# Attention stage: keys and values from one product, and the routing steps of VectorE rearranged

## The diff under test

Keys and values come out of one product: the weights of keys and values stand side by side, so that the product has the keys in partitions 0 to 63 and the values, turned, in 64 to 127. ScalarE copies the keys twice (once for each half of the partitions) and the values once, and TensorE turns the values with two transposes in the next pair. On VectorE the routing is rearranged: raw logits, keys and a scratch row stand in unused columns of a bank of PSUM; the one-hot rows are written once, as float16, and counted from there; the place in an expert's region comes ready from the product of the counts; two casts fall together with reductions; and the shifts of both layer norms are made by GpSimd. Some steps stand at other pairs than before.

```diff
-        c_wq, c_wkk, c_wvv, c_wo, c_bias = carve(region_ac, [2048, 256, 256, 2048, HEADS * KEYS])
+        c_wq, c_wkv, c_vT, c_wo, c_bias = carve(region_ac, [2048, 256, SEQ, 2048, HEADS * KEYS])
         c_wq = c_wq.rearrange("p (k n) -> p k n", k=KD)
-        c_wkk = c_wkk.rearrange("p (k n) -> p k n", k=KD)
-        c_wvv = c_wvv.rearrange("p (k n) -> p k n", k=KD)
+        c_wkv = c_wkv.rearrange("p (k n) -> p k n", k=KD)
...
+        route_raw, route_key, route_tmp = (psH[:, 0, a:a + 32] for a in (400, 432, 464))
...
-        keys_x = psX[:, 0:SEQ]
-        values_x = psX[:, SEQ:512].rearrange("p (i n) -> p i n", i=QT)
+        keys_values_x = psX[:, 0:SEQ]
+        values_x = psX[:, SEQ:SEQ + QT * DH].rearrange("p (i n) -> p i n", i=QT)
...
+                pe.wait_ge(C.kvT_ready, 3 * b + 2)
...
         def pe_kv(pe, b, odd):
             pe.wait_ge(C.xnT_ready, 2 * b + 2)
             for k in range(KD):
-                pe.matmul(keys_x, c_wkk[:, k, :], c_xnT[:, odd, k, :],
-                          start=(k == 0), stop=(k == KD - 1))
+                last = pe.matmul(keys_values_x, c_wkv[:, k, :], c_xnT[:, odd, k, :],
+                                 start=(k == 0), stop=(k == KD - 1))
+            last.then_inc(C.kv_mm, 1)
+
+        def pe_v_turn(pe, b):
+            pe.wait_ge(C.kvT_ready, 3 * b + 3)
             for i in range(QT):
-                for k in range(KD):
-                    last = pe.matmul(values_x[:, i, :], c_xnT[:, odd, k, i * P:(i + 1) * P], c_wvv[:, k, :],
-                                     start=(k == 0), stop=(k == KD - 1))
-            last.then_inc(C.kv_mm, 1)
+                last = pe.transpose(values_x[:, i, :], c_vT[DH:P, i * P:(i + 1) * P], ident[DH:P, DH:P])
+            last.then_inc(C.v_turned, 1)
...
-            own, earlier = oh16[:, 32 * b:32 * b + 32], prev16[:, :].unsqueeze(1).to_broadcast([P, QT, 16])
-            pe.matmul(bank[:, 0:32], before16[:, :], own, start=True, stop=False, skip_group_check=True)
-            pe.matmul(bank[:, 16:32], ones16[:, :], own[:, 0:16], start=False, stop=False, skip_group_check=True)
-            last = pe.matmul(bank[:, 0:32].rearrange("p (i e) -> p i e", i=QT), ones16[:, :], earlier, start=False, stop=True,
-                             skip_group_check=True)
+            hot = d_hot[:, b % 2, :]
+            earlier, own = hot[:, 0:16], [hot[:, 16 + 32 * c:48 + 32 * c] for c in range(2)]
+            pe.matmul(bank[:, 0:32], before16[:, :], own[0], start=True, stop=False, skip_group_check=True)
+            pe.matmul(bank[:, 0:32], before16[:, :], own[1], start=False, stop=False, skip_group_check=True)
+            for c in range(2):
+                pe.matmul(bank[:, 16:32], ones16[:, :], own[c][:, 0:16], start=False, stop=False, skip_group_check=True)
+            last = pe.matmul(bank[:, 0:32].rearrange("p (i e) -> p i e", i=QT), ones16[:, :],
+                             earlier.unsqueeze(1).to_broadcast([P, QT, 16]), start=False, stop=True, skip_group_check=True)
             if b == BATCH - 1:
-                pe.matmul(bank[:, 32:48], ones16[:, :], prev16[:, :], start=False, stop=False, skip_group_check=True)
-                pe.matmul(bank[:, 32:48], ones16[:, :], own[:, 0:16], start=False, stop=False, skip_group_check=True)
-                last = pe.matmul(bank[:, 32:48], ones16[:, :], own[:, 16:32], start=False, stop=True, skip_group_check=True)
+                pe.matmul(bank[:, 32:48], ones16[:, :], earlier, start=False, stop=False, skip_group_check=True)
+                for c in range(2):
+                    for i in range(QT):
+                        last = pe.matmul(bank[:, 32:48], ones16[:, :], own[c][:, 16 * i:16 * i + 16], start=False, stop=(c + i == 2),
+                                         skip_group_check=True)
             last.then_inc(D.prefix_done, 1)
...
+                    pe_z_counts(pe, b - 3, route_key)
...
+                    pe_z_logits(pe, b - 2, route_raw)
...
+                if j == 6 and not last:
+                    pe_v_turn(pe, b + 1)
...
-        def act_k(act, b):
+        def act_kv(act, b):
             act.wait_ge(C.kv_mm, b + 1)
             wait(act, C.s_mm, 8 * b)
-            nc.scalar.copy(c_kT[:, 1:KEYS1].rearrange("p (i b k) -> p i b k", i=QT, b=4),
-                           keys_x.rearrange("p (i k b) -> p i b k", i=QT, b=4)).then_inc(C.kT_ready, 1)
+            for half in (slice(0, DH), slice(DH, P)):
+                nc.scalar.copy(c_kT[half, 1:KEYS1].rearrange("p (i b k) -> p i b k", i=QT, b=4),
+                               keys_values_x[0:DH, :].rearrange("p (i k b) -> p i b k", i=QT, b=4)).then_inc(C.kvT_ready, 1)
+            wait(act, C.v_turned, b)
+            nc.scalar.copy(c_vT[DH:P, :], keys_values_x[DH:P, :]).then_inc(C.kvT_ready, 1)
...
-        def dve_row_shift(dve, b):
-
-            dve.wait_ge(C.rstd_done, b + 1)
-            nc.vector.scalar_tensor_tensor(out=in_shift[:, :], in0=in_mv[:, :, 0:1].rearrange("p i o -> p (i o)"), scalar=-1.0,
-                                           in1=in_rstd[:, :], op0=ALU.mult, op1=ALU.mult).then_inc(C.in_shifted, 1)
-
         def dve_v(dve, b):
 
 
-            dve.wait_ge(C.kv_mm, b + 1)
-            dve.wait_ge(C.kT_ready, b + 1)
+            dve.wait_ge(C.v_turned, b + 1)
             wait(dve, C.pv_mm, 8 * (b - 1))
-            nc.vector.scalar_tensor_tensor(out=c_v[:, b % 2, :, :], in0=values_x[:, :, 0:DH], scalar=1.0,
+            nc.vector.scalar_tensor_tensor(out=c_v[:, b % 2, :, :], in0=values_x, scalar=1.0,
...
-        def dve_key(dve, b, bank):
-            dve.wait_ge(D.logits_done, b + 1)
-            dve_settled(dve)
-            logits = bank[:, 0:32].rearrange("p (i e) -> p i e", i=QT)
-            settling(nc.vector.tensor_copy(t_raw, logits))
-            nc.vector.tensor_tensor(t_key, logits, d_eb[:, :].unsqueeze(1).to_broadcast([P, QT, 16]), ALU.add).then_inc(D.psx_read, 1)
-
+        class RouteHome:
+
+            def __init__(self, raw, key, tmp):
+                self.raw, self.key, self.tmp = (a.rearrange("p (i e) -> p i e", i=QT) for a in (raw, key, tmp))
+
+        in_psum = RouteHome(route_raw, route_key, route_tmp)
+        in_sbuf = RouteHome(t_raw, t_key, t_tmp[:, 0:32])
         t_work = t_tmp.rearrange("p (c i e) -> p c i e", c=2, i=QT)
+
+        def hot_of(b):
+            return d_hot[:, b % 2, 16:80].rearrange("p (c i e) -> p c i e", c=2, i=QT)
 
         def per_row(ap):
             return ap.unsqueeze(2).to_broadcast([P, QT, 16])
 
-        def dve_best(dve, b, c):
-
-
-            top, tmp, rank = t_top[:, 2 * c:2 * c + 2], t_work[:, 0, :, :], rank8[:, 0:16].unsqueeze(1).to_broadcast([P, QT, 16])
+        def dve_key(dve, b, bank, home):
+            dve.wait_ge(D.logits_done, b + 1)
+            dve_settled(dve)
+            logits = bank[:, 0:32].rearrange("p (i e) -> p i e", i=QT)
+            if home is in_sbuf:
+                settling(nc.vector.tensor_copy(home.raw, logits))
+            nc.vector.tensor_tensor(home.key, logits, d_eb[:, :].unsqueeze(1).to_broadcast([P, QT, 16]), ALU.add).then_inc(D.psx_read, 1)
+
+        def dve_best(dve, b, c, home):
+
+
+            top, rank = t_top[:, 2 * c:2 * c + 2], rank8[:, 0:16].unsqueeze(1).to_broadcast([P, QT, 16])
             dve.wait_ge(D.psx_read, 2 * b + 1)
             dve_settled(dve)
-            settling(nc.vector.tensor_reduce(top, t_key, AX_X, ALU.max))
-            dve_settled(dve)
-            settling(nc.vector.tensor_tensor(tmp, t_key, per_row(top), ALU.is_equal))
-            dve_settled(dve)
-            settling(nc.vector.tensor_tensor(tmp, tmp, rank, ALU.mult))
-
-        def dve_onehot(dve, b, c):
-            tmp, den = t_work[:, 0, :, :], t_den[:, 0:2]
-            dve_settled(dve)
-            settling(nc.vector.tensor_reduce(den, tmp, AX_X, ALU.max))
-            dve_settled(dve)
-            settling(nc.vector.tensor_tensor(t_oh[:, c, :, :], tmp, per_row(den), ALU.is_equal))
+            settling(nc.vector.tensor_reduce(top, home.key, AX_X, ALU.max))
+            dve_settled(dve)
+            settling(nc.vector.tensor_tensor(home.tmp, home.key, per_row(top), ALU.is_equal))
+            dve_settled(dve)
+            settling(nc.vector.tensor_tensor(home.tmp, home.tmp, rank, ALU.mult))
+
+        def dve_onehot(dve, b, c, home):
+            den, hot = t_den[:, 0:2], hot_of(b)[:, c, :, :]
+            dve_settled(dve)
+            settling(nc.vector.tensor_reduce(den, home.tmp, AX_X, ALU.max))
             dve_settled(dve)
             if c == 0:
-                settling(nc.vector.scalar_tensor_tensor(out=t_key, in0=t_oh[:, 0, :, :], scalar=LOWEST, in1=t_key,
+                settling(nc.vector.tensor_tensor(hot, home.tmp, per_row(den), ALU.is_equal))
+                dve_settled(dve)
+                settling(nc.vector.scalar_tensor_tensor(out=home.key, in0=hot, scalar=LOWEST, in1=home.key,
                                                         op0=ALU.mult, op1=ALU.add))
```

(183 more changed lines are left out.)

15 lines of the change are left out of this document (1 added, 14 removed).

## The computation

```python
# attention (called with BATCH 8, N = 256, DIM = 256, H = 16, DH = 64)
xn = layernorm(x, g_in)
q = (xn @ Wq).reshape(b, n, H, DH).transpose(0, 2, 1, 3) * scale
kv = xn @ Wkv                      # one key and one value of 64 for all 16 heads
k, v = kv[..., :DH], kv[..., DH:]
k = concat([null key, k]); v = concat([null value, v])
sim = einsum('bhid,bjd->bhij', q, k) + bias      # then causal mask and key mask
out = einsum('bhij,bjd->bhid', softmax(sim), v) @ Wo
z = layernorm(out, g_out)

# the mixture of experts that takes z: E = 16, TOP_K = 2
logits = z @ gate_w.T
_, topk_idx = top_k(logits + expert_bias, TOP_K)
topk_w = take_along_axis(sigmoid(logits), topk_idx)     # and normalised
...
x = x + ffn(z)
```

## Baseline

| | |
|---|---|
| median of 3 runs | 790.69 us (789.55 to 794.36) |
| profiled execution, its own time | 792.98 us |
| its span | 791.2 us |
| mean granted TensorE clock | 0.95 |
| busy share: TensorE, VectorE, ScalarE, GpSimd | 89%, 60%, 46%, 53% |

### Its profile

How to read it: one execution, slowest core, us unless ns; L and a number is a source line. 1 busy time by engine, 2 the same in 40 slices (tenths; PEclk the granted TensorE clock), 3 DMA queues, 4 the chain that set the end, 5 groups by cost and what they waited for, 6 DMA issues and landing times. The chain is left out here.

```text
span 791.2 us, 15701 instructions
## 1 busy us (share of the span) xinstructions
PE 707.0 (89%) x4481; PEld 554.5 (70%) x4482; DVE 475.8 (60%) x1751; ACT 363.2 (46%) x1068; POOL 422.1 (53%) x506
## 2 busy tenths in 40 slices
PE   8889999769999999967899989898988868899998
PEld 5479966649999999844566666565665644799965
DVE  1724475672232223337788899989898846155557
ACT  3556612243222222145566665556555423677602
POOL 1077337425554852263749486958685635056640
PEclk9899999759999999998999999999999988899999
DMA  9736535429898773299987877767786863355547
GB/s 323 280 115 186 145 109 164 123 82 343 314 322 282 217 229 126 75 384 311 303 273 257 264 234 261 253 230 256 254 271 227 258 199 128 98 161 160 154 143 249
DMA packets 101035, 173.41 MB, mean 219 GB/s; under 512 B 10976, under 2 KB 77792, under 8 KB 99936
## 3 DMA queue, kind: packets, MB, share of 16 engines
q1 hardware_dynamic: 79392, 117.03, 44.8%
q0 software_dynamic: 10944, 30.03, 12.3%
q10 hardware_dynamic: 10624, 25.46, 9.3%
HBM read 111.86 MB, written 60.62 MB: 218 GB/s over the span
## 5 line engine op out<-in xcount | busy, mean ns | idle before, releaser
L2179 POOL TENSOR_TENSOR work<-work,region_ac 128x386 f32<-128x386 f32 x128 | 119.3, 941 | 70.4 <-ACT work L1695 34.9
L1708 ACT ACTIVATE work<-work 128x129 f32<-128x129 f32 (+1 forms) x256 | 114.3, 448 | 87.9 <-DVE work L1840 87.2
L1504 PE MATMUL psL<-region_bd,work 128*64 128x256 f32 (+1 forms) x512 | 58.0, 349 | 29.6 <-DMA region_bd<-c_blocks 28.3
L1865 DVE STREAM_TRANSPOSE region_bd<-work 128x384 f32<-128x384 f32 x128 | 73.0, 570 | 7.4 <-DMA c_blocks<-region_bd 6.0
L1504 PEld LDWEIGHTS psL<-region_bd,work 128*64 128x64 f32 x512 | 32.1, 140 | 63.3 <-DMA region_bd<-c_blocks 44.8
L1477 PE MATMUL psY<-work,region_ac 128*128 128x256 f32 x256 | 73.8, 413 | 2.1 <-ACT work L1702 2.1
L1367 POOL DMA_INDIRECT d_pairs<-work,home x47 | 46.2, 982 | 45.1 <-DVE home_f L1119 27.8
L1515 PE MATMUL psM<-region_ac,work 128*128 128x256 f32 x256 | 67.8, 389 | 0.0
L1356 POOL DMA_INDIRECT b_pairs<-work,home x39 | 38.0, 974 | 49.8 <-DVE work L1063 46.6
L1037 ACT ACTIVATE work<-work 128x512 f32<-128x512 f32 x39 | 24.6, 630 | 85.3 <-DVE work L1056 85.3
L1348 POOL DMA_INDIRECT work<-in_x,inv x39 | 37.2, 953 | 46.6 <-DVE inv L1276 35.1
(11 more groups left out here) (367 smaller groups left out, 1591.7 us busy)
## 6 DMA issues: line engine op xcount, KB each, us to landing
c_blocks<-region_bd SPq DMA_DIRECT2D x64, 512.0 KB, 3.1
region_bd<-c_blocks SPq DMA_DIRECT2D x64, 512.0 KB, 4.8
region_bd<-in_b_w ACTq DMA_DIRECT2D x37, 512.0 KB, 4.7
work<-d_rows SPq DMA_DIRECT2D x47, 132.0 KB, 2.3
a_slots<-work SPq DMA_DIRECT2D x19, 256.0 KB, 2.3
region_bd<-in_b_w SPq DMA_DIRECT2D x1, 4096.0 KB, 15.2
region_bd<-in_d_w SPq DMA_DIRECT2D x1, 4096.0 KB, 19.9
work<-d_pairs SPq DMA_DIRECT2D x16, 256.0 KB, 4.7
```

The source lines that it names most:

```text
L1504: last = pe.matmul(psL[DH * o:DH * o + DH, queries].rearrange("p (i a q) -> p i a q", a=4, q=32), c_v[:, b % 2, n, :], weights[:, o, block ...
L1708: nc.scalar.activation(c_p[:, j % 2, o, a:z], c_sc[:, o, a:z], ACT.Exp, scale=-1.0, bias=c_min[:, o, i:i + 1], accum_out=c_sum[:, j % 2, o ...
L1865: nc.vector.transpose(out=c_x1[:, p % 2, :, (QT + 1) * o:(QT + 1) * (o + 1), :].rearrange("p b i q -> p i b q"), in_=c_p[:, j % 2, o, 1:1 ...
L2179: pool.tensor_tensor(c_bm[:, 2 * (j % 2) + o, :], c_mp, c_bias[:, 2 * j + o, :], ALU.subtract).then_inc(C.bm_ready, 1)
```

## Expected

The prediction took VectorE to bound the kernel where the change acts: 790.7 us less 18.7 us leaving VectorE, plus 4 us given back as waits, made 776 us, 8 times in 10 between 767 and 787.

## On the chip

The kernel now needs 1.4% less time.

| | before | after |
|---|---|---|
| median, same chip, 10 executions each | 790.63 us | 780.43 us (777.99 to 786.7) |
| ratio, 95% interval | | 0.986 (0.9822 to 0.9898) |
| profiled execution, its own time | 792.98 us | 773.14 us |
| its span | 791.2 us | 771.4 us |
| its mean granted TensorE clock | 0.95 | 0.967 |

The change makes the kernel 10.2 us faster. The pair of traces is 19.8 us apart, twice what the medians are: it shows where time went, but more of it than a usual execution gains.

What follows compares the result with a forecast made beforehand.

Steps and rivals of the forecast that it cites:

- What bounds the stage: From 560 to 600 us, VectorE bounds the kernel, busy 37.1 of 40 us, with TensorE at 35.5.
- What leaves VectorE: Over six batches routed in the stage, 13.7 us from three groups and 5 us from smaller ones: 18.7 us.
- the one-hot sum: In VectorE's routing, the float16 sum of the one-hots goes altogether: 4.9 us.
- the counting: In VectorE's routing, eleven additions of 4.6 us become one reduction a batch, some 1.3 us: 3.3 us go.
- the 24 small steps in PSUM: In VectorE's routing, operations of 383 and 414 ns read PSUM, at 170 ns: about 5.5 of 9.6 us go.
- The smaller groups: On VectorE, two shifts, a cast, the placing, a copy and the comparison with the maximum bring an estimated 5 us.
- What comes back as waits: In the stage, TensorE's waits for blocks from HBM and its own little room give back 4 us.
- ScalarE's two further copies: In pair 5, ScalarE gets two more copies and has idle time for them; no term in the sum.
- The tail: Last batch's routing behind attention: three VectorE steps fewer, four small products and two GpSimd steps more; effect nothing.
- The strongest way to slower: In pair 5, two further copies delay ScalarE's exponentials, 2 us in each of eight batches: 797 us; slower by over 1%: 0.04.

## Looking back

### Why the prediction was right in direction and 4 us too low

The prediction was 776 us, the measured median 780.4. The main cause of the measured gain is VectorE's routing work in attention: fewer steps, and small steps that no longer wait for GpSimd. With the routing steps and the shifts changed and the old products of keys and values kept, the kernel took 779.6 us, ratio 0.9838, the whole gain; with the single product alone it took 791.1 us against 792.8, ratio 0.9997. With the routing's rows (logits, keys and a scratch row) put back in SBUF and the one-hot sum and the counting in two additions put back, and everything else as changed, the ratio was 1.0033 (1.0 to 1.0067).

1. What bounds the stage. The prediction said VectorE, busy 37.1 of 40 us. This held: over five whole batches VectorE's busy time fell by 15.7 us (168.5 to 152.8) and the stretch by 14.9 us (187.0 to 172.0).

2. What leaves VectorE. The prediction summed 18.7 us; over the whole kernel it is 19.1 us (475.8 to 456.7). By terms: the one-hot sum 4.9, as said; the counting 2.9 for 3.3, as its reduction took 287 ns and not 221; the 24 small steps in PSUM 4.9 for 5.5 (9.6 to 4.7 us), as they took 192 and 199 ns and not 170. The smaller groups were put at 5 us by an estimate. By their rows those that it names (the shifts, the cast, the placing, the copy, the comparison with the maximum) bring some 8 us, and the two multiplications with the one-hots, which it left out, some 3 more (434 and 510 ns before, 202 after). Against that stand VectorE's steps ahead of the two inverse roots, which grew by some 2 us (247 to 397 ns and 169 to 300 ns), and overlaps: the durations of neighbouring instructions overlap in the trace, so that in sum they fell by 23.3 us (560.7 to 537.4) and the busy time by 19.1. That the total came within 0.4 us is in part luck.

3. Why the same steps cost half. A step with two inputs in SBUF that started while GpSimd was at a sum of 256 or 386 columns lasted until that sum was done. The mean of 383 ns of the product with the ranks is made of short and long ones; over the whole trace, shortest, median and longest in ns, the kernel before and then the changed one with the rows in PSUM:

```profile
L1937 DVE TENSOR_TENSOR region_bd<-region_bd,rank x16: 192/194/648, 442.2 to 663.5; 128x32 f32<-128x32 f32 x16
```

```profile
L1946 DVE TENSOR_TENSOR psH<-psH,rank x12: 199/199/200, 432.4 to 614.7; 128x32 f32<-128x32 f32 x12
```

Of the twelve in attention before, five took 646 to 648 ns, each started 0.12 us after a GpSimd sum of 256 columns, and seven 192 to 196 ns. The pair from the kernel before, first VectorE, then GpSimd (start, duration, in us):

```profile
566.08 0.43 DVE L1944 TENSOR_TENSOR region_bd<-region_bd 128x32 f32<-128x32 f32 x1
566.54 0.93 DVE L1950 TENSOR_TENSOR oh<-region_bd 128x32 f16<-128x32 f32 x1
```

```profile
565.05 1.41 POOL L2223 TENSOR_TENSOR region_bd<-acc,g_out 128x256 f32<-128x256 f32 x2
566.42 1.01 POOL L2179 TENSOR_TENSOR work<-work,region_ac 128x386 f32<-128x386 f32 x1
```

The sum of 32 columns starts at 566.54 and ends at 567.47, GpSimd's sum of 386 columns at 567.43. At 632.12 us, with nothing on GpSimd beside it, the same instruction took 0.19 us. With the rows back in SBUF one line of code shows it without other differences of form: 838 ns with both inputs in SBUF, 183 ns with one of them in PSUM. The Trainium skill, SBUF — State Buffer, section "Who interferes with whom", says that a VectorE instruction with two inputs in SBUF contends with a GpSimd instruction that reads SBUF, and that with at most one such input (and outside its two-port modes) it does not. The same page of the Trainium skill, section "Summary: rules for kernel authors", adds that of the two the one issued second blocks until the first is done. The traces agree for GpSimd's sums: the five one-hot sums of 930 to 950 ns in the kernel before each started 0.12 to 0.14 us after a sum of 386 columns and ended 0.05 us after it. They do not for its power function on two columns (0.71 us, both inputs in SBUF): a product with the ranks that started 0.27 us into it took 0.19 us.

4. What comes back as waits. This is the term that was off in size. The prediction gave back 4 us, for the round trip of the blocks through HBM and for TensorE, itself nearly full. The busy time fell by 19.1 us and the median time by 10.2, so 8.9 us did not show in the time. The first of these numbers is from one pair of traces and the second from ten executions of each: in the pair itself hardly anything came back, for the span fell by 19.8 us and VectorE's idle time over five batches went from 18.4 to 19.2 us. The 8.9 us belong to usual executions of the changed kernel, and of those no trace was kept.

   One candidate is a wait that the prediction did not have. It wrote of ScalarE's two further copies "with idle time", and asked only whether ScalarE has room. It has; but TensorE stands in program order behind the last of them, with the queries and the output product of that pair waiting too, 1.1 us in each batch, in a stage where it is itself busy 37 of 40 us. With the two transposes moved behind those products the ratio went from 0.986 to 0.9787, 5.8 us by those ratios (four executions, the intervals just overlapping). The traces do not confirm it: with the transposes moved, TensorE's wait for the blocks was 14.7 us in 160 instead of 10.6, which makes up for the 4.5 us of the other wait, and five batches took 173.0 us against 172.0. So the wait for the blocks (17.9 us in the kernel before) did not grow with the change, but in that trace it took up the time that the shorter wait gave. With the old products kept there is no wait for the copy of the values at all, and that kernel was no faster than the changed one (0.9838 against 0.986). The other candidate is the clock: the profiled execution, in which nothing came back, has a mean granted clock of 0.967, the others 0.948 to 0.958. The rest of the 8.9 us, some 3 us, was not tested apart.

5. The tail was put at nothing. From VectorE's last product with the reciprocals, at the end of attention, to the end the traces take 141.3 us before and 138.7 us after (791.2 - 649.9, 771.4 - 632.75), in executions with different clocks; no run isolates it.

6. The strongest way to slower, that ScalarE's copies hold up the exponentials in every batch, did not happen: with the single product alone the time did not move, and VectorE's wait for the exponentials in after is 1.1 us in 160.

What stays open is how the gain splits between the rows in PSUM and the two steps. With only the rows back in SBUF the executions ran from 775.9 to 793.3 us. The five lowest give 0.9871 (0.9827 to 0.9915), which does not part from 0.986; the median of all ten, 788.0 us, is 0.994 of the kernel before. With only the two steps back it was 784.7 us, 0.9879 (0.985 to 0.9909). With both, 1.0033. So each alone costs little by these ratios, and both together all of the gain; whether the rows alone cost nothing or about half of it, these runs do not say.

### What to carry to other kernels

Where VectorE bounds a stage and GpSimd works beside it, look at the shortest and the longest of the small two-input operations and not only at their mean: if the same 32 columns take 190 ns at one time and 650 to 950 ns at another, see what GpSimd was doing, and try one operand in PSUM as well as fewer steps. When a product is cut on one engine by adding copies on another, ask not only whether the copying engine has room but who stands behind the copy in program order, and try the consumer after the work that is already ready.

### What the runs showed of the hardware

One float16 sum of 32 columns had a median of 933 ns (193 to 950) in the kernel before: five times 930 to 950 ns behind a GpSimd sum of 386 columns, once 648 ns behind one of 256, and twice 193 ns with no such sum. Two kernels that both carried the sum, from the same operands in SBUF, showed 264 and 793 ns as its mean: those of about 0.9 us started 0.12 to 0.13 us after GpSimd's long sum and those of 0.26 to 0.44 us started 0.19 to 0.36 us before it. So a step's price can change threefold by an edit elsewhere. The two kernels with the rows in SBUF (in otherwise changed form) spread over 17 and 18 us from execution to execution, the changed kernel over 9; whether this is the cause is open, for the kernel before, its rows in SBUF too, spread over 4 to 11 us.

The granted TensorE clock differs from execution to execution and the time with it. Of 19 executions of the kernel before on one chip, those at 0.957 to 0.961 took 786.9 to 791.3 us and those at 0.944 took 794.3 to 796.7 us. In the trace of before the clock lies between its two levels, 1.2 and 2.4 GHz, in some short stretches of attention, here two in which TensorE was busy for 6.1 and 6.0 of 8 us:

```profile
460.00:468.00 8.00, 6.06 (x34) 4.20 (x32) 7.19 (x34) 4.68 (x19) 6.95 (x10) 0.79 0.83 266
...
508.00:516.00 8.00, 5.97 (x35) 4.06 (x32) 6.78 (x32) 5.61 (x20) 7.03 (x8) 0.79 0.76 251
```

The profiled execution of after has 1.00 through all of 364 to 620 us, where the kernel before has 0.96 over its five batches; its mean of 0.967 is above the 0.948 to 0.958 of the other executions of the changed kernel, all of which took longer. How much of the 10.2 us is clock given back by a busier TensorE was not tested.
